# QKV projection of each layer's first tiles in fp32 from the weights as loaded, with the weight splits moved and the slot's lists reordered

### What does this kernel compute?

```python
def _L0_ffn_ref(x, Wqkv, q_scale, k_scale, Wo, ln_g, ln_b, W1, b1, W2, b2):
    for i in range(DEPTH):                                  # 6
        x = attn_layer(shift_tokens(x), Wqkv[i], ...) + x   # qkv = x @ Wqkv: 256 -> 3 * 1024, fp32
        x = ffn_layer(shift_tokens(x), ...) + x
    return x
x = x + _L0_ffn_ref(_L0_cond_ref(x, cond_1024, Wx, Wh, b), ...)
```

### What does the change do?

A tile is `raw` if no tile before it in its layer asks (scores queries): the first scored tile of each layer, and the keys-only tiles ahead of it. A raw tile is projected by one fp32 matmul of 512 columns in place of three fp32r ones, from the weights as loaded and from x as it stands; it has no high and low part of x. The loaded weights get a place for each of the six pieces, and the parts of x two places instead of three. The splits of a layer now run in the slot where its first scored tile is projected and in the next one, for the first layer too; the quarter splits in the LSTM's steps are gone, and the load schedule in those steps is moved. `xn` and `xnT` use the buffers `pr` and `pT`. The lists of GpSimd, TensorE, ScalarE and VectorE stand in another order in some places.

```diff
+        self.raw = self.first_asks
+        self.first_split = not self.raw and all(t.raw for t in before)
...
-            shared.high_done.wait(pool, TILES[0], 1)
-            shared.low_done.inc(shared.low_part(TILES[0]))
...
-                if t - SPLITS in range(PIECES * QUARTERS):
-                    pieces_of_w.split_high(act, *divmod(t - SPLITS, QUARTERS))
...
-                if t - SPLITS - QUARTERS in range(PIECES * QUARTERS):
-                    pieces_of_w.split_low(dve, *divmod(t - SPLITS - QUARTERS, QUARTERS))
...
             def qkv(y, c, k):
...
+                    if y.raw:
+                        pieces_of_w.raw_ready(pe, y.l, c)
+                    if y.first_split:
+                        pieces_of_w.low_ready(pe, y.l, c)
...
+                if y.raw:
+                    ins = nc.tensor.matmul(mm[bank(y, c)][:, :], whole(y, k), wq_raw[:, c, k, :], start=(k == 1), stop=(k == 0))
...
 # TensorE's list
-                w2_rows(p, 2)
...
-                turn_qk(k, 1)
                 keep_busy(draining(x, y), 8)
                 turn_p(x, 0)
                 scores(x, 1)
+                turn_qk(k, 1)
                 turn_p(x, 1)
                 qkv(y, 2, 1)
+                qkv(y, 3, 1)
                 values(x, 0)
+                turn_qk(k, 3)
                 qkv(y, 2, 0)
-                qkv(y, 3, 1)
-                turn_qk(k, 3)
...
 # ScalarE's list
-                split_w(x, slice(0, 1), late=True)
...
+                exp(x, 1, 1)
+                square(y, 0)
                 exp(x, 1, 2)
-                exp(x, 1, 1)
                 exp(x, 1, 3)
-                square(y, 0)
+                raw_copy(y, 0)
                 take_p(x, 0)
-                raw_copy(y, 0)
...
-                split_w(x, slice(1, None), late=True)
                 take_o(x, 1)
-                split_w(y, slice(0, 2))
+                split_w(y, 0)
+                split_w(y, 1)
                 take_turned(y, 0)
+                split_w(y, 2)
                 take_turned(y, 1)
+                split_w(y, 3)
...
                 take_v(y, 5)
-                split_w(y, slice(2, None))
+                split_w(y, 4)
+                split_w(y, 5)
                 mask_seed(y, 2)
...
 # VectorE's list
+                split_w(x, 4)
                 row_max(x, 1)
-                rot_mul(k, 3)
-                split_w(x, slice(0, 1), late=True)
...
+                rot_sum(y, 2)
+                fin_add(y, 1)
+                split_w(x, 5)
                 rot_mul(y, 3)
-                fin_add(y, 1)
-                split_w(x, slice(1, 2), late=True)
-                split_w(x, slice(2, 3), late=True)
...
-                rot_sum(y, 2)
                 standardise(x)
+                split_w(y, 0)
+                split_w(y, 1)
                 fin_add(y, 2)
                 v_before(y)
                 rot_sum(y, 3)
-                split_w(y, slice(0, 1))
+                split_w(y, 2)
                 fin_add(y, 3)
+                split_w(y, 3)
...
-                split_w(y, slice(1, None))
```

More of the change, by code:

```diff
@@ L29 @@
 PIECES, PIECE = 6, 512
-STAGES = 4
 HG = 4
@@ L73 @@
 STARTS = (RUN_IN - SEG, RUN_IN)
-SPLITS, QUARTERS = 16, 4
 HEAD_STEPS = 8
@@ L178, in __init__ @@
         self.xb = sb("xb", [P, KT * (SPAN + 2)])
-        self.x_high, self.x_low = (sb(name, [P, 3, KT, TILE], F32R) for name in ("x_high", "x_low"))
+        self.x_high, self.x_low = (sb(name, [P, 2, KT, TILE], F32R) for name in ("x_high", "x_low"))
         self.kT = sb("kT", [P, 2, HEADS // 2, 3 * WINDOW])
@@ L184, in __init__ @@
         self.cleared, self.x0_in = sem("layers_cleared"), sem("x0_in")
-        self.high_done, self.low_done = Count(sem("high_done"), lambda tile: (1,)), Count(sem("low_done"), lambda tile: (1,))
+        self.high_done, self.low_done = Count(sem("high_done"), lambda tile: () if tile.raw else (1,)), Count(sem("low_done"), lambda tile: () if tile.raw else (1,))
     def shifted(self, c):
@@ L190, in high_part @@
     def high_part(self, tile):
-        return self.nc.scalar.activation(self.x_high[:, tile.i % 3, :, :], self.shifted(tile.c), ACT.Identity)
+        return self.nc.scalar.activation(self.x_high[:, tile.i % 2, :, :], self.shifted(tile.c), ACT.Identity)
     def low_part(self, tile):
-        return self.nc.gpsimd.tensor_tensor(self.x_low[:, tile.i % 3, :, :], self.shifted(tile.c), self.x_high[:, tile.i % 3, :, :], ALU.subtract)
+        return self.nc.gpsimd.tensor_tensor(self.x_low[:, tile.i % 2, :, :], self.shifted(tile.c), self.x_high[:, tile.i % 2, :, :], ALU.subtract)
     def clear_edges(self, signal):
@@ L255, in lstm_stage @@
         wx_in, wh_in = [sem(f"wx_in{k}") for k in range(KT)], [sem(f"wh_in{k}") for k in range(KT)]
-        blanked, ended, again_edged, again_high, again_low = sem("blanked"), sem("ended"), sem("again_edged"), sem("again_high"), sem("again_low")
+        blanked, ended, again_edged = sem("blanked"), sem("ended"), sem("again_edged")
         bias_ready, wx_ready, cleared, bits_set = sem("bias_ready"), sem("wx_ready"), sem("cleared"), sem("bits_set")
@@ L314, in _ @@
             with pool.If(apart_ > 0):
-                shared.low_done.wait(pool, TILES[0], 1)
                 with pool.Fori(0, SEGS - 1):
@@ L322, in _ @@
                 shared.clear_edges(again_edged)
-                pool.wait_ge(again_high, 1)
-                shared.low_part(TILES[0]).then_inc(again_low, 1)
-                pool.wait_ge(again_low, 1)
         @block.tensor
@@ L392, in _ @@
                     pe.sem_clear(go_pe)
-                pe.wait_ge(again_low, 1)
+                pe.wait_ge(again_edged, len(EDGES))
         @block.scalar
@@ L419, in _ @@
                 tanhs(first, t)
-                if t - SPLITS in range(PIECES * QUARTERS):
-                    pieces_of_w.split_high(act, *divmod(t - SPLITS, QUARTERS))
-            act.wait_ge(shared.x0_in, len(EDGES))
-            shared.high_done.inc(shared.high_part(TILES[0]))
             act.wait_ge(flag_set, 1)
@@ L432, in _ @@
                     act.sem_clear(go_act)
-                act.wait_ge(again_edged, len(EDGES))
-                shared.high_part(TILES[0]).then_inc(again_high, 1)
-                act.wait_ge(again_high, 1)
         @block.vector
@@ L579, in layer_stage @@
         Wo, W1, W2 = dram
-        wq_high, wq_low = pieces_of_w.high, pieces_of_w.low
+        wq_high, wq_low, wq_raw = pieces_of_w.high, pieces_of_w.low, pieces_of_w.raw
         wo = wo_[:, :].rearrange("p (k n) -> p k n", n=DIM)
@@ L605, in layer_stage @@
         rsd = sb("rsd", [P, 1])
-        xn = sb("xn", [P, DIM])
-        xnT = sb("xnT", [P, KT, TILE])
+        xn = pr[:, 0, 0:DIM]
+        xnT = pT[:, 0, 0:KT * TILE].rearrange("p (k t) -> p k t", k=KT)
         def pb(name):
@@ L672, in own, with whole @@
             return own_columns(buf)[:, k, x.c * TILE + k + x.lo:(x.c + 1) * TILE + k]
+        def whole(y, k):
+            return own_columns(xa)[:, k, y.c * TILE:(y.c + 1) * TILE]
         def before_edge(buf, n):
@@ L722, in layer_stage, with used_before @@
         U_ORDER = [2, 3, 4, 5, 0, 1]
[L724 to L730, removed]
+        def used_before(l, c):
+            return [t for t in TILES if t.l == l and t.last][0], c + 1
         def bank(y, c):
             return y.pieces.index(c) % 2
-        def ahead_of(l):
-            return l * PIECES + STAGES
         @block.sync
@@ L742, in slot @@
             def slot(p, x, y, k):
-                if y is not None and y.last and not y.final:
-                    for n in range(ahead_of(y.l + 1), min(ahead_of(y.l + 2), DEPTH * PIECES)):
-                        pieces_of_w.load(sp, n)
+                if x is not None and x.first_asks and not x.final:
+                    for c in range(PIECES):
+                        pieces_of_w.low_ready(sp, x.l, c)
+                        pe_mm.wait(sp, x, c + 1)
+                        pieces_of_w.load(sp, x.l + 1, c)
                 if x is not None and x.last and not x.final:
@@ L765, in split_x @@
             def split_x(tile):
+                if tile.raw:
+                    return
                 high_done.wait(pool, tile, 1)
@@ L831, in slot @@
             def slot(p, x, y, k):
-                k_before(y)
                 table(k)
@@ L840, in slot @@
                 norm(k, 3)
+                k_before(y)
                 turn(y, 0, 0)
@@ L845, in slot @@
                 norm(y, 0)
-                turn(y, 2, 0)
                 norm(y, 1)
                 turn(y, 3, 0)
+                turn(y, 2, 0)
                 turn(y, 2, 1)
@@ L886, in qkv @@
                     if c == y.pieces[0]:
-                        low_done.wait(pe, y, 1)
-                    if y.first or y.first_asks:
-                        pe.wait_ge(pieces_of_w.low_done, y.l * PIECES + c + 1)
+                        if not y.raw:
+                            low_done.wait(pe, y, 1)
+                        elif y.l:
```

(117 more changed lines are left out.)

### Where does the old version spend its time?

One profiled execution on the slowest core, in us unless ns is written; L12 is line 12 of the kernel. 1 busy time (PEld: TensorE's weight loads), 2 busy tenths in 40 slices (PEclk: granted clock), 3 DMA queues, 4 the chain that ended last, 5 costly groups with the idle time before them and its releaser, 6 DMA issues.

```text
span 961.2 us, 27919 instructions; the slowest of 8 cores (956.2 to 961.2 us)
## 1 busy us (share of the span) xinstructions
PE 842.8 (88%) x11207; PEld 680.0 (71%) x11207; DVE 639.5 (67%) x1611; ACT 653.6 (68%) x1813; POOL 464.1 (48%) x592
## 2 busy tenths in 40 slices
PE   6677777778899999999998999989999999999987
PEld 3455555555778777878877888768787778777866
DVE  3556665555666778676678666796778677867761
ACT  1334433332797788779787977887788778877882
POOL 1000011114555768765575556676656665666530
PEclk8999999999899999999999999999999999999999
DMA  5230111200000004220013300032102410121000
GB/s 142 91 98 25 56 60 47 80 19 3 1 2 1 2 1 133 61 78 3 1 40 120 112 2 1 10 124 106 34 2 89 146 36 2 45 103 37 6 8 6
DMA packets 11430, 46.45 MB, mean 48 GB/s; under 512 B 1440, under 2 KB 2720, under 8 KB 10016
## 3 DMA queue, kind: packets, MB, share of 16 engines
q1 hardware_dynamic: 11152, 44.43, 14.5%
q10 hardware_dynamic: 144, 0.18, 0.1%
HBM read 44.21 MB, written 0.39 MB: 46 GB/s over the span
## 4 chain that ended last, share of the span: by engine, by line
PE 43%; ACT 33%; DVE 13%; issue 7%; POOL 2%; DMA 2%; DVEq 0%; SPq 0%; POOLq 0%; ACTq 0%
ACT pr L1196 15%; PE st L1008 8%; PE mm L897 5%; PE ports L334 5%; PE st L984 4%; PE st L975 4%; PE tt L910 3%; ACT pT L1130 3%; ACT raw L1130 3%; ACT L1196 2%; PE dd L960 2%; PE vv L1008 2%; ACT state L404 2%; ACT sq L1156 2%; ACT tcell L412 2%
## 5 line engine op out<-in xcount | busy, mean ns | idle before, releaser
L794 POOL TENSOR_TENSOR turned<-raw,rotl 128x256 f32<-128x256 f32 x176 | 134.5, 784 | 153.6 <-issue 98.5
L897 PE MATMUL mm<-wq_high,x_high 128*128 128x512 f32 x280 | 125.9, 450 | 7.3 <-issue 3.3
L1196 ACT ACTIVATE pr<-st,nb,qn 128x128 f32<-128x128 f32 x264 | 118.2, 497 | 0.4
L897 PE MATMUL mm<-wq_low,x_high 128*128 128x512 f32 x280 | 111.9, 400 | 0.0
L897 PE MATMUL mm<-wq_high,x_low 128*128 128x512 f32 x280 | 111.7, 399 | 0.0
L303 POOL TENSOR_SCALAR xa<-hT 128x20 f32<-128x20 f32 x64 | 16.7, 291 | 196.1 <-DVE hT L477 196.1
L334 PE MATMUL ports<-wh,hT 128*32 128x128 f32 x1136 | 48.5, 280 | 57.1 <-DVE hT L477 52.6
L404 ACT ACTIVATE state<-ports 128x128 f32<-128x128 f32 x72 | 20.0, 278 | 114.2 <-PE ports L334 102.8
L334 PEld LDWEIGHTS ports<-wh,hT 128*32 128x32 f32 x1136 | 30.1, 109 | 89.7 <-issue 88.0
L805 POOL TENSOR_TENSOR qn<-ss,power 128x8 f32<-128x8 f32 x44 | 87.0, 1976 | 3.7
L346 PE MATMUL of_x<-wx,xs 128*32 128x256 f32 x1152 | 81.2, 390 | 4.9 <-DVE wx L487 4.3
(11 more groups left out here) (148 smaller groups left out, 2311.0 us busy)
## 6 DMA issues: line engine op xcount, KB each, us to landing
wq_stage<-in_Wqkv SPq DMA_DIRECT2D x36, 512.0 KB, 4.0
w<-in_W SPq DMA_DIRECT2D x5, 1408.0 KB, 6.6
wo<-in_Wo SPq DMA_DIRECT2D x5, 1024.0 KB, 5.7
w<-in_W SPq DMA_DIRECT2D x5, 768.0 KB, 4.2
w<-in_W SPq DMA_DIRECT2D x2, 704.0 KB, 4.2
wx<-in_Wx SPq DMA_DIRECT2D x2, 512.0 KB, 7.5
wh<-in_Wh SPq DMA_DIRECT2D x2, 512.0 KB, 12.0
wo<-in_Wo SPq DMA_DIRECT2D x2, 512.0 KB, 4.4
```

What stands on the lines that cost most here:

```text
L794: ins = nc.gpsimd.tensor_tensor(dst[:, :, a, :], src[:, :, 1 - a, :], tab[:, :, a, :].broadcast_to([P, 8, HALF]), ALU.mult)
L897: ins = nc.tensor.matmul(mm[bank(y, c)][:, :], x_part[:, place, k, :], w_part[:, c, k, :], start=(k == 1 and n == 0), stop=(k == 0 and n = ...
L1196: ins = nc.scalar.activation(pr[:, q % 2, n * TILE:(n + 1) * TILE], columns(st_of[q], n), ACT.Exp, bias=nb[:, at:at + 1], scale=qn[:, x.b, ...
```

### How long did it take before?

| | |
|---|---|
| median of 3 runs | 963.14 us (960.91 to 963.6) |
| the profiled execution's own time | 963.0 us |
| its span on the slowest core | 961.2 us (cores 956.2 to 961.2) |
| TensorE matmul busy | 842.8 us, 88% |
| VectorE busy | 639.5 us, 67% |
| ScalarE busy | 653.6 us, 68% |
| GpSimd busy | 464.1 us, 48% |
| chain that ended last | PE 43%, ACT 33%, DVE 13%, issue 7% |

### Did it help?

The edit cost 2.6% of the run time.

The changed kernel takes 989.6 us (median) against 963.6 us: 1.0265 times as long, with a 95% interval of 1.0242 to 1.0289. That is slower by 26 us; the forecast was 966 us. The ratio and its interval leave out three of the twelve executions, which took over 1050 us while the cores of one die had a lower granted clock.

The account below looks back on a forecast made before the run. No single engine was taken to bound the layers; losses are what handovers between ScalarE, TensorE and the normalisation chain cannot hide. Terms 8 - 13 - 2 + 11.5 + 3 - 3.5 = +4 us; forecast 966 us, range 955 to 976.

Parts of the forecast that it names:

- The first slots: Slot of a layer's first tile: late splits leaving five such places give back about 13 us, shorter waits another 2.
- The price of fp32: TensorE's projections: 512 columns cost about 0.90 us; 88 groups add about 18 us of work, half hidden, so +8 us.
- The second slots: Two splits, 1 us each on ScalarE, right ahead of the exponentials, six times: about +11.5 us.
- The first tile: The first tile of all has four more splits among its own copies: +3 us.
- The LSTM: Recurrent stage loses its 24 quarter splits: 2.68 instead of 2.84 us a step, about -3.5 us.
- The order of the lists: New order put at nothing in plain slots, since ScalarE's row stays as full as it was.
- The way to a faster kernel: fp32 work hides entirely, the new order hides the slot-end splits: about 954 us; faster by over 0.3% given 0.33.

### Why was the prediction wrong, and where it was right?

The main cause of the 26 us is the weight splits at their new places, together with the fall of TensorE's clock that one of them brought. Three edits, one on top of the other, take it away. With VectorE's first two split subtractions moved behind `rot_sum(y, 3)`, the kernel took 980.8 us instead of 989.6. With the first layer's splits also back in the LSTM's steps it took 974.6 us. With the splits of pieces 4 and 5 in the five later layers also cut to almost nothing it took 964.0 us, 0.9986 (0.996 to 1.0012) times the kernel before. The first two are changes of place alone; the third leaves work out, so it shows what these splits cost where they stand, and not that another place would be free.

- **The first slots: the step that failed.** The forecast was that the slot projecting a layer's first scored tile would win 13 us over five layers from the late splits that leave it and 2 us from waits, and lose 8 us to fp32. It put no price on the four splits that now run inside that same slot, so it counted four splits out and none in. ScalarE does four there in both kernels (and only three of the five slots had late splits before; the two with a keys-only tile had their four at the start). At their new place they were dearer: two subtractions, 2.42 us, stood on VectorE ahead of the addition that TensorE's next transposes needed; TensorE waited 2.44 us, its clock was then granted at 0.54 and 0.60, and 24 feed-forward products that take 2.84 us at full clock took nearly 4. These slots took 35.3 us, against 33.9 before and 33.0 with the two subtractions moved. Instead of winning 7 us they lost 8.4, and 11.5 us turned on one change of order on VectorE. Of these 11.5 us, 3.5 are the wait and 8 the clock: in four of the 40 such slots (five layers, eight cores) the same wait left the clock at 1.00, and they were 1.6 us shorter. The forecast had no term for the clock. Even mended, the slots win only 0.9 us each over before, and 0.2 where a keys-only tile is in the slot and took 41.3, not the 2.6 forecast.
- **The price of fp32: near.** Forecast were 0.90 us for 512 columns and 18 us of TensorE work over 88 products; measured are 0.86 us and 14 us. Of it 8 us were put on the path. With 14 us more of such work added the kernel grew by only 3.4 us, but the clock fell in 14 first slots instead of 36. At equal clock 5.9 us of 12.2 us of added work showed. By that about half of fp32's own 14 us is on the path, some 7 us; this is an estimate, as no run put the three fp32r products back.
- **The second slots: near, for a reason that was half right.** Two splits at the end of each first slot were put at 11.5 us over six layers, 1.9 us each. The slots behind took 33.0 us against 31.4. Cut to 8 columns in five layers, these splits gave back 8.3 us in those slots, 1.7 us each. That they cost this because they stand right ahead of the exponentials was not right: in the middle of the next slot they cost nearly the same (32.8 us, kernel 988.2 us).
- **The first tile: near.** Its four splits were put at +3 us, and the two behind it at about 2 more. Taking all six out of the layers gave back 6 us of the kernel's time, and moved the end of the first tile's feed-forward net from 276.5 to 271.1 us (median of the cores). On five of the eight cores the clock had fallen to 0.50 for 10.3 us there, which made the slot behind about 2 us longer, so a part of the 6 us is clock, for which the forecast had no term.
- **The LSTM: wrong.** A gain of 3.5 us was read from two windows, 901 TensorE instructions in 40 us with splits and 956 without. Without any split the same windows made 896 and 960. Two windows of one run differ in more than the one thing named; nothing was gained (194.6 us for the recurrent stage against 194.3 before).
- **The order of the lists: right for plain slots.** They took 31.13 us against 31.07.
- **The way to a faster kernel** was put at about 954 us for fp32 and the two splits all hidden. Taking these 8 and 11.5 us out of the forecast's own sum gives about 948 us, below its range of 955 to 976 us. (The sum itself, +4 us on 963.1, makes 967 us and not 966.)

Three parts stay open: how much of the time of the first slots is fp32, since only added work was measured; what the new order of the lists gives or costs in the two slots at a layer's start, which no run undid alone; and the last 2 us by which the first tile ends later than before with its splits back in the LSTM.

### What carries over to other kernels?

When work is moved, price it in the slot that it enters with the same care as in the one that it leaves, on every engine that does a part of it: here four splits inside the slot were priced on neither ScalarE nor VectorE. Look in each in-order list at what stands right behind the inserted piece and who waits for that, and then at what that waiter holds up in its own list. A wait that is new on TensorE may cost more than its length: here 0.7 us for the wait and 1.6 us for the clock behind it. And where the clock can fall, compare slots at the same clock before reading the time of a whole kernel. A gain read from two windows of one run wants a second difference before it enters a sum.

### What did the runs show of the hardware?

- A TensorE wait of 2.44 us was followed by a fall of the granted clock in 36 of the 40 slots that project the first scored tile of a later layer (0.54 and 0.60 in the two windows of 2 us behind it), where four transposes took 1.12 us instead of 0.60. In the other four the same wait left it at 1.00, and the slot was 1.6 us shorter. A wait of 2.11 us at the same place, with 14 us more TensorE work in the kernel, was followed by a fall in 14 of 40, again at 1.6 us. The fall is thus no fixed price of a wait, and it differs from core to core: the slot in which the first layer's second tile is scored took 33.1 to 33.3 us on the four cores where the clock fell and 31.2 us where it didn't.
- In the first 300 us the cores of one program differ by up to 5 us, in the kernel before too (the first tile's last gelu at 267.7 us on core 0 and 272.4 us on core 5, where the granted clock of single stretches was 0.70 to 0.81). A change that acts there needs the same core compared, and its clock beside it.
